# The last 8 rows of four divided loads of x: all on one half of the DMA engines, or two on each half

## The edit

Four loads stay divided, the same four, into 120 and 8 rows, each with a short transfer of 9 rows. In pairs 2 and 6 the order stays: 120 rows, 8 rows, then the 9 short rows. In pairs 4 and 7 the 9 short rows come between the 120 and the 8 rows. By the code's count, after 120 rows from engine 5 the next engine is 4: the 8 rows then go to engines 4 to 11 as before, or, behind the 9 short rows, to engines 13 to 15 and 0 to 4. In both orders the next load begins at engine 5 again. The first and last short transfers (5 and 11 rows) and all bytes stay as they were.

```diff
-SKIPPED = 4
-PARTED = (2, 4, 6, 7)
-X_CUT = 120
 WORDS = 16
-SHIFT = SKIPPED + 1
-RETURN = 16 + SHIFT - (SKIPPED + ROWS - X_CUT)
-CUTS = (SHIFT,) + (RETURN,) * len(PARTED) + (16 - SHIFT,)
+FIRST_SHORT = 5
+LAST_SHORT = 11
+WHOLE = ((0, 128, 0),)
+
+LOW = ((0, 120, 0), (120, 128, 0), (0, 0, 9))
+HIGH = ((0, 120, 0), (120, 128, 9))
+
+PLAN = {2: LOW, 3: WHOLE, 4: HIGH, 5: WHOLE, 6: LOW, 7: HIGH}
...
-                for lo, hi in x_rows(tile // X_BATCH):
-                    nc.gpsimd.dma_start(x_sb[lo:hi, buf:buf + X_BATCH, 0:F * D],
-                                        x_rows_of[lo:hi, tile:tile + X_BATCH, :]).then_inc(
-                                            pair_loaded[buf // X_BATCH], 16)
-                if tile // X_BATCH in PARTED:
-                    shifts += 1
-                    load_words(CUTS[shifts], shifts)
-            load_words(CUTS[shifts + 1], shifts + 1)
...
+                for lo, hi, short in PLAN[pair]:
+                    if short:
+                        load_words(short)
+                    if hi > lo:
+                        nc.gpsimd.dma_start(x_sb[lo:hi, buf:buf + X_BATCH, 0:F * D],
+                                            x_rows_of[lo:hi, X_BATCH * pair:X_BATCH * (pair + 1), :]).then_inc(
+                                                pair_loaded[buf // X_BATCH], 16)
+            load_words(LAST_SHORT)
```

More of the change, by code:

```diff
@@ L25 @@
 X_GAP = 16
-SKIPPED = 4
-PARTED = (2, 4, 6, 7)
-X_CUT = 120
 WORDS = 16
-SHIFT = SKIPPED + 1
-RETURN = 16 + SHIFT - (SKIPPED + ROWS - X_CUT)
-CUTS = (SHIFT,) + (RETURN,) * len(PARTED) + (16 - SHIFT,)
+FIRST_SHORT = 5
[4 more added lines that the diff above has]
+PLAN = {2: LOW, 3: WHOLE, 4: HIGH, 5: WHOLE, 6: LOW, 7: HIGH}
+SHORTS = 2 + sum(short > 0 for plan in PLAN.values() for _, _, short in plan)
 HEAD = 17
@@ L76, with pair_dmas @@
 assert all(PLACE["turn", t, X_PARTS[0]] == t * TILE_FILLS for t in range(TILES + 1))
[L79 to L85, removed]
+def pair_dmas(pair):
+    return sum(hi > lo for lo, hi, _ in PLAN[pair])
+assert X_BUFS == 2 * X_BATCH and TILES == X_BATCH * (max(PLAN) + 1)
+assert all(sum(hi - lo for lo, hi, _ in plan) == ROWS for plan in PLAN.values())
 assert FILLS * FILL == PAIRS and CHUNK * STORES == TILES * PAIRS and CHUNK_FILLS * FILL == CHUNK
@@ L133, in bilinear_kernel @@
         ident = sbuf("ident", [ROWS, ROWS], fp32)
-        words = sbuf("words", [16, len(CUTS), X_BATCH, WORDS], fp32)
+        words = sbuf("words", [16, SHORTS, X_BATCH, WORDS], fp32)
         psum = ctx.enter_context(nc.psum_tensor("psum", [ROWS, SLOTS, FILL * D], fp32))
@@ L141, in bilinear_kernel @@
         pair_loaded = [sem(f"pair_loaded{b}") for b in range(X_BUFS // X_BATCH)]
-        words_loaded = [sem(f"words_loaded{n}") for n in range(len(CUTS))]
+        words_loaded = [sem(f"words_loaded{n}") for n in range(SHORTS)]
         x_head_loaded = sem("x_head_loaded")
@@ L281, in _ @@
                             pair = tile // X_BATCH
-                            dmas = sum(len(x_rows(p)) for p in range(2 + pair % 2, pair + 1, 2))
+                            dmas = sum(pair_dmas(p) for p in range(2 + pair % 2, pair + 1, 2))
                             act.wait_ge(pair_loaded[pair % 2], 16 * dmas)
@@ L320, in _, with load_words @@
                                     base=0, pattern=[[-1, ROWS]], channel_multiplier=1).then_inc(ident_ready, 1)
-            def load_words(rows, n):
-                nc.gpsimd.dma_start(words[0:rows, n, :, :], x_rows_of[0:rows, 0:X_BATCH, 0:WORDS]).then_inc(words_loaded[n], 16)
-            shifts = 0
-            load_words(CUTS[shifts], shifts)
-            for tile in range(X_BUFS, TILES, X_BATCH):
-                by_vector = PLACE["products", tile - X_BUFS + X_BATCH - 1, FILLS - 1]
-                pool.wait_ge(freed[by_vector % SLOTS], by_vector // SLOTS + 1)
-                buf = tile % X_BUFS
-                for lo, hi in x_rows(tile // X_BATCH):
-                    nc.gpsimd.dma_start(x_sb[lo:hi, buf:buf + X_BATCH, 0:F * D],
-                                        x_rows_of[lo:hi, tile:tile + X_BATCH, :]).then_inc(
-                                            pair_loaded[buf // X_BATCH], 16)
-                if tile // X_BATCH in PARTED:
-                    shifts += 1
-                    load_words(CUTS[shifts], shifts)
-            load_words(CUTS[shifts + 1], shifts + 1)
-            for n in range(len(CUTS)):
+            shorts = 0
+            def load_words(rows):
+                nonlocal shorts
+                nc.gpsimd.dma_start(words[0:rows, shorts, :, :], x_rows_of[0:rows, 0:X_BATCH, 0:WORDS]).then_inc(
+                    words_loaded[shorts], 16)
+                shorts += 1
+            load_words(FIRST_SHORT)
+            for pair in PLAN:
+                by_vector = PLACE["products", X_BATCH * pair - X_BUFS + X_BATCH - 1, FILLS - 1]
+                pool.wait_ge(freed[by_vector % SLOTS], by_vector // SLOTS + 1)
+                buf = X_BATCH * pair % X_BUFS
+                for lo, hi, short in PLAN[pair]:
[6 more added lines that the diff above has]
+            load_words(LAST_SHORT)
+            for n in range(SHORTS):
                 pool.wait_ge(words_loaded[n], 16)
```

## The program it belongs to

```python
B, F, D = 2048, 32, 64                       # all float32
idx_i, idx_j = np.triu_indices(F, k=1)       # P = 496 pairs of fields
vi = inputs[:, idx_i, :]
vj = inputs[:, idx_j, :]
vidots = jnp.einsum('bpd,pde->bpe', vi, W)   # W: (P, D, D)
y = vidots * vj                              # (2048, 496, 64), 260 MB
```

## Baseline

| what | value |
|---|---|
| time, median of 3 runs | 673.78 us (673.66 to 674.1) |
| the profiled execution: its time, its span | 673.71 us, 671.9 us |
| VectorE busy | 596.8 us (89%) |
| TensorE busy | 580.1 us (86%) |
| DMA: bytes moved, mean rate over the span | 285.14 MB, 424 GB/s |
| queue of the stores and of SyncE's loads, share of 16 engines | 94.9% |
| queue of GpSimd's loads, share of 16 engines | 4.5% |

### Its profile

The page is one execution under the profiler, slowest core; times in us unless marked ns, Lnnn a source line. Parts: engine busy times, 40 slices in busy tenths (PEclk is TensorE's granted clock), DMA queues, the critical chain, the costliest instruction groups (busy, mean ns, idle before and its releaser), DMA issues.

```text
span 671.9 us, 7778 instructions
## 1 busy us (share of the span) xinstructions
PE 580.1 (86%) x3144; PEld 320.0 (48%) x3144; DVE 596.8 (89%) x976; ACT 98.2 (15%) x97; POOL 10.9 (2%) x22
## 2 busy tenths in 40 slices
PE   5989997999969999799987989979998899999950
PEld 3544554545426454354544445444454545445430
DVE  2979997999969999799997999979998899999970
ACT  2111110111102111110111102011110111111000
POOL 0000010000000001000000001000010000000000
PEclk9999998899999999999998999989997899999995
DMA  9999999999999999999999999999999999999996
GB/s 367 423 435 428 423 430 426 439 429 428 434 428 432 435 437 413 424 436 434 431 413 438 434 431 427 416 435 430 429 421 425 430 425 429 437 435 434 429 435 291
DMA packets 12831, 285.14 MB, mean 424 GB/s; under 512 B 1680, under 2 KB 1680, under 8 KB 2192
## 3 DMA queue, kind: packets, MB, share of 16 engines
q1 hardware_dynamic: 10800, 272.37, 94.9%
q0 software_dynamic: 2016, 12.59, 4.5%
HBM read 24.91 MB, written 260.05 MB: 424 GB/s over the span
## 4 chain that ended last, share of the span: by engine, by line
DMA 52%; DVE 42%; PE 2%; issue 1%; ACT 0%; DVEq 0%
DMA y<-ring 51%; DVE ring L311 42%; PE psum L217 1%; PE psum L202 1%; DMA x_sb<-x 1%; ACT x_t L294 0%; ACT x_t L293 0%; ACT x_t L292 0%; DVEq L266 0%; DVEq L115 0%
## 5 line engine op out<-in xcount | busy, mean ns | idle before, releaser
L311 DVE TENSOR_TENSOR ring<-psum,x_sb 128x1024 f32<-128x1024 f32 (+15 forms) x976 | 596.8, 693 | 55.2 <-DMA y<-ring 41.2
L217 PE MATMUL psum<-w_sb,x_t 64*128 64x512 f32 (+7 forms) x2880 | 541.9, 497 | 55.4 <-DVE ring L311 39.9
L217 PEld LDWEIGHTS psum<-w_sb,x_t 64*128 64x128 f32 x2880 | 289.2, 190 | 288.2 <-DVE ring L311 221.6
L292 ACT COPY x_t<-psum 128x1024 f32<-128x1024 f32 x32 | 32.4, 1014 | 520.1 <-PE psum L202 520.1
L202 PE MATMUL psum<-ident,x_sb 128*128 128x128 f32 x264 | 39.0, 295 | 12.6 <-DVE ring L311 5.4
L202 PEld LDWEIGHTS psum<-ident,x_sb 128*128 128x128 f32 x264 | 30.8, 150 | 39.8 <-issue 29.1
L293 ACT COPY x_t<-psum 64x1024 f32<-64x1024 f32 x32 | 32.3, 1010 | 0.4
L294 ACT COPY x_t<-psum 64x1024 f32<-64x1024 f32 x32 | 32.2, 1005 | 0.4
L333 POOL DMA_DIRECT2D x_sb<-x x10 | 6.7, 675 | 485.4 <-DVE ring L311 485.4
L323 POOL DMA_DIRECT2D words<-x x6 | 3.5, 588 | 0.3 <-issue 0.3
L292 ACT ACT_TABLE_LOAD x1 | 1.3, 1283 | 0.9 <-PEq L354 0.9
## 6 DMA issues: line engine op xcount, KB each, us to landing
y<-ring SPq DMA_DIRECT2D x62, 4096.0 KB, 20.4
x_sb<-x POOLq DMA_DIRECT2D x4, 1920.0 KB, 29.7
w_sb<-w SPq DMA_DIRECT2D x4, 1024.0 KB, 11.6
x_sb<-x POOLq DMA_DIRECT2D x2, 2048.0 KB, 29.6
x_sb<-x SPq DMA_DIRECT2D x3, 1024.0 KB, 25.0
w_sb<-w SPq DMA_DIRECT2D x2, 1280.0 KB, 18.5
w_sb<-w SPq DMA_DIRECT2D x1, 768.0 KB, 6.7
x_sb<-x SPq DMA_DIRECT2D x1, 544.0 KB, 3.6
```

The costliest lines, as they stand in the source:

```text
L217: product = nc.tensor.matmul(in_psum(slot, lo, hi), x_t[rows, entry(LEFT[lo], h), :], w_sb[rows, col:col + (hi - lo) * D], start=True, sto ...
L292: nc.scalar.copy(x_t[:, same, :], turned)
L311: last = nc.vector.tensor_tensor(in_ring(place + lo % FILL, hi - lo), in_psum(n % SLOTS, lo, hi), right_factors(tile, lo, hi), ALU.mult)
```

## On the chip

The edit hardly moved the run time (+0.14%).

The changed kernel takes 674.80 us (median of 22 runs, 673.74 to 675.14) against 673.75 us before (22 runs, 672.91 to 674.46). The ratio is 1.0014 with a 95% interval of 1.0008 to 1.002, so the loss is 0.5 to 1.3 us. The profiled execution of the changed kernel took 674.82 us, with a span of 673.0 us, 1.1 us more than before.

What follows compares the result with a forecast made beforehand. The DMA engines were taken to bound the kernel, those with the most bytes setting the end. 673.8 - 1.2 us (two rows off the heaviest) = 672.6 us, shaded to 672.7 us for some remaining lateness; range 671.7 to 674.0 us.

Steps and rivals of the forecast that it cites:

- two rows on the heaviest engines: Engines 5 to 11 go from four rows more than the others to two more: 1.2 us less on the end-setting path.
- That DMA bounds the kernel and the last engine sets the end: DMA engines busy throughout 130 to 640 us at 429 GB/s; the engines with the most bytes, not the mean, set the time.
- That the late engines are the seven with the most bytes, 5 to 11,: Tail past 666 us: 14 engine-us, near the 17 of seven engines with 2.4 us more each; inferred, no single-engine row.
- That moving the 8 rows behind a short transfer costs nothing: Loads of x: later landing of the 8 rows costs nothing; x is loaded long before needed, 33.3 us to landing, four buffers.
- The other side named in the prediction,: Tail's late engines among 13 to 3, slow otherwise, get two rows more: 673.8 + 1.2 = 675.0 us; slower by over 0.2%: 0.10.

## Review

### Why the prediction was wrong

The prediction was 672.7 us (671.7 to 674.0), faster by two rows on the heaviest engines; the time is 674.80 us, 1.05 us slower than before.

**That DMA bounds the kernel and the last engine sets the end** was right. At 429 GB/s in both kernels from 130 to 640 us the engines are busy for their whole time, and the extra microsecond stands in the tail, where one engine sends its last 32 KB packet.

**That the late engines are the seven with the most bytes, 5 to 11,** is the step that failed. It was inferred from a tail of 14 engine-us against the 17 that four rows on seven engines would make. Those engines do make up most of the tail: where the rows of each engine could be counted, the seven ended at 667.2 to 670.0 us and seven of the eight with fewer rows at 665.3 to 666.5 us. But the very last engine is another. The packet records, joined into one chain for each engine, show it: it is engine 4 by the code's count, the one with the fewest rows, left out by the 120-row loads. Every store gives each engine eight packets of 32 KB, and those of engine 4 are 40 ns longer than the 1,213 ns of the others, some 20 us over the kernel. It ended 1.08 us after the next engine in the kernel before and 1.40 us after it in the changed one. Its bytes are the same in both kernels, so the rows taken from engines 5 to 11 were not on the path that sets the end, and the 1.2 us were not gained. Leaving engine 4 out of the 8 rows in two loads as well, with a short transfer still ahead of them, gave 673.46 us, 1.34 us under the changed kernel; two rows are 1.24 us.

**That moving the 8 rows behind a short transfer costs nothing** failed, too: it was judged by whether x arrives in time, and not by what it does to the engine that ends last. The main cause of the measured loss is this order. With all 8 rows left on engines 4 to 11, a short transfer put ahead of them in two loads gave 674.78 us, the time of the change (674.80), and the same transfer put behind them gave 674.00 us. In four loads with two transfers each it was 675.09 against 674.08 us. So the order costs 0.78 and 1.01 us with the rows in place, against a loss of 1.05 us.

**The other side named in the prediction,** 675.0 us because engines 13 to 3 get two rows more, came near the time by luck, for the cause was another: the kernel with the rows back on engines 4 to 11 and a short transfer ahead is as slow. There was something to it all the same: with all four loads in the new place and order (675.19 us) another engine, with four rows more than before, ended 0.27 us after engine 4. With two rows more, in the changed kernel, it still ends 1.40 us ahead of engine 4.

**How the order costs time** is seen in part in the packets of engine 4. The 32 KB packet of a store right ahead of its first 8 KB half of a row of x takes some 300 ns more. With the 8 rows right behind the 120, this is one of about ten that are slow anyway; behind a short transfer it is an additional one, 289 ns in the last load of the changed kernel, with 75 ns on the packet before it. Against the usual 40 ns these two packets make 0.28 us; once in each of two loads that is an estimated 0.6 us of the 1.05 us, inside the 0.5 to 1.3 us of the interval. The rest isn't accounted for: the trace of the changed kernel also shows 0.42 us more in a load whose order is the old one, and between traces engine 4's time over a load of unchanged order scattered by 0.4 us either way. So the medians carry the finding, and the packets suggest how. Why these packets are slow, and why nearly every packet of this engine is as long as TensorE and VectorE work, was not settled; no run moved the left-out place to another engine.

The Trainium skill, in "DMA: Bandwidth & Descriptors", section "Queues, rings and completion order", says that each engine takes turns between its queues packet by packet. The trace agrees: during a load of x each small packet on engine 4 is followed by one 32 KB packet of a store, of 1.21 to 1.6 us. The section "Latency and other measured facts" of that page names engines 7 and 15 as usually slower. Here one engine is slower by 40.3 ns a packet; it is 4 by the code's count, which takes the first transfer to start at engine 0. No record has the chip's own number, so no run here shows whether it is one of those two.

### What to carry to other kernels

When DMA engines bound a kernel, the engine that ends last need not be the one with the most bytes; find it by its own packets before moving work between engines, for here moving bytes among the others gained nothing. If a load is cut unevenly to spare a slow engine, that engine may well be near the path, and a small transfer put ahead of its data is to be priced on it: here 0.25 to 0.39 us a load. A difference of 0.1% needs medians of ten runs and a control with the same packets in the other order; here single executions of one kernel were up to 1.5 us apart, more than the effect.

### What the runs showed of the hardware

- One of 16 engines took 1,253 ns instead of 1,213 ns for a 32 KB packet on average from 560 to 640 us, where no load of x was under way. In all eight traces it is the engine left out by the 120-row loads, with a mean excess of 40 to 41 ns. In all eight the excess is 0 to 5 ns from 653 us on, after the last instruction of TensorE and VectorE.
- A transfer that uses fewer than 16 engines isn't nothing for the rest: the engine that the 120 rows leave out gets 4-byte packets in their place. Each of these takes 7 to 9 ns (16 ns once) but takes a turn between two packets of the stores.
- Late in such a load the 32 KB packets of that engine take 200 to 380 ns more, about ten of them in pair 7 of the kernel before (288, 258, 263, ...), some 2 us that no byte of its own accounts for.
